# Two attention stages as one run of units, with the projections of neighbouring blocks between them

**Profile.** One profiled execution on the slowest core, in us unless ns is written; L12 is line 12 of the kernel. 1 busy time (PEld: TensorE's weight loads), 2 busy tenths in 40 slices (PEclk: granted clock), 3 DMA queues, 4 the chain that ended last, 5 costly groups with the idle time before them and its releaser, 6 DMA issues. The chain is left out here.

```text
span 4789.0 us, 59229 instructions
## 1 busy us (share of the span) xinstructions
PE 4375.6 (91%) x21136; PEld 3380.3 (71%) x21136; DVE 2473.8 (52%) x5865; ACT 1370.6 (29%) x2348; POOL 343.4 (7%) x140
## 2 busy tenths in 40 slices
PE   6787887889999999999999997999999985999999
PEld 3566676668888888888888885555555543888887
DVE  2676565868666666666666634444333332222222
ACT  2343343323121212121212113333333322333332
POOL 2988000000000000000000000000000000000000
PEclk8888999889999999999999999999999997999999
DMA  5444113637465656565555653101111129300100
GB/s 198 182 174 156 61 42 118 225 110 271 158 204 166 197 173 192 178 186 184 180 180 165 204 160 103 36 29 35 37 37 37 37 95 345 154 26 26 53 26 35
DMA packets 193458, 619.34 MB, mean 129 GB/s; under 512 B 55460, under 2 KB 56484, under 8 KB 159500
## 3 DMA queue, kind: packets, MB, share of 16 engines
q1 hardware_dynamic: 187244, 558.46, 34.9%
q0 software_dynamic: 3744, 50.33, 2.7%
q10 hardware_dynamic: 2304, 8.39, 0.4%
HBM read 505.70 MB, written 111.43 MB: 129 GB/s over the span
## 5 line engine op out<-in xcount | busy, mean ns | idle before, releaser
L321 PE MATMUL ff_work<-ff_xnT_s,ff_w_s 128*128 128x512 f32 x4608 | 1099.0, 392 | 2.1 <-issue 1.4
L321 PEld LDWEIGHTS ff_work<-ff_xnT_s,ff_w_s 128*128 128x128 f32 x4608 | 871.5, 189 | 184.6 <-issue 2.2
L321 PE MATMUL ff_acc<-ff_w_s,ff_hid_s 128*128 128x512 f32 x3072 | 762.4, 397 | 0.0
L321 PEld LDWEIGHTS ff_acc<-ff_w_s,ff_hid_s 128*128 128x128 f32 x3072 | 574.0, 190 | 117.4
L1371 DVE TENSOR_TENSOR ff_hid_s<-ff_hid,ff_hid_s 128x512 fp32r<-128x512 f32 x256 | 176.9, 691 | 613.3 <-ACT ff_hid_s L1283 612.3
L841 DVE TENSOR_REDUCE at_mx<-at_score 128x4 f32<-128x616 f32 x256 | 204.3, 798 | 401.8 <-PE at_score L691 392.9
L321 PE MATMUL ff_acc<-ff_wcon,ff_room 128*128 128x512 f32 x1536 | 368.6, 390 | 0.0
L321 PE MATMUL ff_work<-ff_room,ff_wexp 128*128 128x512 f32 x1536 | 366.4, 389 | 1.6 <-DVE ff_room L1729 1.6
L1739 DVE TENSOR_TENSOR ff_room<-ff_act,ff_room 128x512 fp32r<-128x512 f32 x128 | 88.7, 693 | 499.5 <-ACT ff_room L1706 499.5
L321 PEld LDWEIGHTS ff_work<-ff_room,ff_wexp 128*128 128x128 f32 x1536 | 288.2, 188 | 61.8 <-issue 2.0
L321 PEld LDWEIGHTS ff_acc<-ff_wcon,ff_room 128*128 128x128 f32 x1536 | 287.7, 188 | 59.5
(11 more groups left out here) (175 smaller groups left out, 5250.6 us busy)
## 6 DMA issues: line engine op xcount, KB each, us to landing
ff_w_s<-scratch_w1s SPq DMA_DIRECT2D x112, 1024.0 KB, 4.9
ff_w_s<-scratch_w2s SPq DMA_DIRECT2D x224, 512.0 KB, 3.8
ff_w_s<-scratch_w1s SPq DMA_DIRECT2D x112, 512.0 KB, 4.1
at_bw<-in_up_w POOLq DMA_DIRECT2D x11, 2048.0 KB, 7.8
at_bw<-in_down_w POOLq DMA_DIRECT2D x11, 2048.0 KB, 7.5
ff_xin<-scratch_x SPq DMA_DIRECT2D x17, 1024.0 KB, 6.4
scratch_x<-at_xres SPq DMA_DIRECT2D x16, 1024.0 KB, 4.5
scratch_w1s<-ff_w_s SPq DMA_DIRECT2D x16, 1024.0 KB, 4.9
```

The source lines that it names most:

```text
L321: last = pe.matmul(out, lhsT(x), rhs(y), start=start and k == 0, stop=stop and k == 2)
```

**Timings so far.**

- time, median of 3 runs: 4793.29 us (4791.19 to 4797.65)
- the profiled execution: 4790.82 us, its span 4789.0 us
- TensorE (PE) busy: 4375.6 us, 91% of the span
- VectorE (DVE) busy: 2473.8 us, 52%
- ScalarE (ACT) busy: 1370.6 us, 29%
- GpSimd (POOL) busy: 343.4 us, 7%
- mean granted TensorE clock: 0.961 of full speed

**Computes.**

```python
def _L0_xattn_ref(queries, keys, values, w_q, b_q, w_k, b_k, w_v, b_v, w_o, b_o):
    q = _split_heads(queries @ w_q.T + b_q)          # 16 heads of 32
    k = _split_heads(keys @ w_k.T + b_k)
    v = _split_heads(values @ w_v.T + b_v)
    scores = jnp.einsum('bhqd,bhkd->bhqk', q, k) / jnp.sqrt(jnp.asarray(D_K, q.dtype))
    attn = jnp.einsum('bhqk,bhkd->bhqd', jax.nn.softmax(scores, axis=-1), v)
    return merged(attn) @ w_o.T + b_o
...
def _L1_xattn_ref(x, context, w_kv, w_q, w_out1, w_out2, gamma):
    k, v = jnp.split(context @ w_kv, 2, axis=-1)      # 16 heads of 64
    q = _split_heads(x @ w_q)
    dots = jnp.einsum('bhid,bhjd->bhij', q, k) * scale
    out = merged(jnp.einsum('bhij,bhjd->bhid', jax.nn.softmax(dots, axis=-1), v))
    out = jax.nn.relu(out @ w_out1) @ w_out2
    return layernorm(out) * gamma
...
x = x + _L0_xattn_ref(_layernorm(x), ctx, ctx, ...)
x = x + _L0_ffn_ref(_layernorm(x), ...)
x = x + _L1_xattn_ref(_layernorm(x), ctx, ...)
x = x + _L1_ffn_ref(_layernorm(x), ...)
```

**Patch.** The units of all 8 blocks form one run of 128 units (group by group, four tiles in each). A table `FILLS` puts pieces of other work between them: the output projection of the block before, the transposes and the q projection of the block behind. Everything is unrolled over the blocks, keys and values are loaded once for each batch instead of for each block, and the layernorm is written in place. The exponential reads the scores in PSUM itself, with the negated maximum as its bias, one instruction for each head; the subtraction on VectorE goes away. Layer 1's projections become split products of three fp32r matmuls: their weights are split once at the start, and the activations at each drain (a high part on ScalarE, a low part on VectorE). The stages get cleanup scopes of their own. The diff, cut to its core (load and store code, and the drains' bookkeeping, are left out):

```diff
...
+FILLS = (
+    {1: [("ot", -1, 3)], 3: [("out", -1, 0)], 4: [("out", -1, 1)], 5: [("out", -1, 2)], 6: [("out", -1, 3)],
+     7: [("ot", 0, 0)], 8: [("xt", 1, 0), ("xt", 1, 1)], 9: [("xt", 1, 2), ("xt", 1, 3)], 10: [("ot", 0, 1)],
+     11: [("q", 1, 0)], 12: [("q", 1, 1)], 13: [("q", 1, 2)], 14: [("ot", 0, 2)], 15: [("q", 1, 3)]},
+    {0: [("q", 0, 7)], 1: [("ot", -1, 6), ("ot", -1, 7)],
+     2: [("r1", -1, 0)], 3: [("r1", -1, 1)], 4: [("r1", -1, 2)], 5: [("r1", -1, 3)],
+     6: [("out", -1, 0)], 7: [("out", -1, 1)], 8: [("out", -1, 2)], 9: [("out", -1, 3), ("ot", 0, 0)],
+     10: [("xt", 1, 0), ("xt", 1, 1), ("ot", 0, 1)], 11: [("xt", 1, 2), ("xt", 1, 3), ("ot", 0, 2)],
+     12: [("q", 1, 0), ("q", 1, 1), ("ot", 0, 3)], 13: [("q", 1, 2), ("q", 1, 3)],
+     14: [("q", 1, 4), ("q", 1, 5), ("ot", 0, 4)], 15: [("q", 1, 6), ("ot", 0, 5)]},
+)
+ROWS_AT = (3, 5)
+Y_AT = 10
...
+    first = [("xt", 0, c) for c in range(DC)] + [("q", 0, f) for f in range(FT - layer)]
+    order = list(first)
+    for b in range(BLOCKS + 1):
+        for k in range(SLOTS):
+            order += fills(b, k)
+            if 0 < b * UNITS + k <= ALL:
+                order.append(("pv", 0, b * UNITS + k - 1))
+    at = {what: n for n, what in enumerate(order)}
...
-            wq = sb("wq", [P, DC, HEADS * dk])
-            wo = sb("wo", [P, FT, D])
-            xnT = sb("xnT", [P, DC, BLOCK])
...
+        wq_s = sb("wq_s", [P, 2, DC, HEADS * dk], F32R)
+        wo_s = sb("wo_s", [P, 2, FT, D], F32R)
+        xnT_s = sb("xnT_s", [P, 2, DC, BLOCK], F32R)
+        oT_s = sb("oT_s", [P, 2, FT, BLOCK], F32R)
...
+        probs = [sb(f"probs{i}", [P, GH, CTX]) for i in range(3)]
...
+            raws = [(qT[:, 2 * c:2 * c + 2, :], wq_s[:, :, c, :]) for c in range(DC)]
+            thirds = [y[:, 0:2, :], y[:, 2:4, :], xres[:, :, :]]
+            raws += [(thirds[k % 3], wo_s[:, :, 2 * k:2 * k + 2, :]) for k in range(4)]
+            raws += [(thirds[(k + 4) % 3], w2_s[:, :, 2 * k:2 * k + 2, :]) for k in range(2)]
...
+        score = [ps(f"score{i}", [P, 2, 512]) for i in range(2)]
+        head_at = lambda j: (j // 2, j % 2) if layer == 0 else (j % 2, j // 2)
+        pt = ps("pt", [P, 2, 512])
+        acc = [ps(f"acc{i}", [P, 512]) for i in range(2)]
...
+                def take(what):
+                    n = at[what]
+                    if n >= 2:
+                        kind, b, i = order[n - 2]
+                        name, each = emptied[kind]
+                        pe.wait_ge(z[name], b * each + i + 1)
+                    return bank_of(what)
...
+                def q(b, f):
+                    pe.wait_ge(z["xt_low"], (b + 1) * DC)
+                    if b == 0:
+                        pe.wait_ge(z["w_low"], AT_ONCE)
+                    bank = take(("q", b, f))
                     for c in range(DC):
+                        last = split_product(pe, bank[:, :], lambda x: wq_s[:, x, c, f * P:(f + 1) * P],
+                                             lambda y: xnT_s[:, y, c, :], c == 0, c == DC - 1)
+                    last.then_inc(z["q"], 1)
...
+                def r1(b, f):
+                    pe.wait_ge(z["ot_low"], (b + 1) * FT)
+                    pe.wait_ge(z["w_low"], 8)
+                    bank = take(("r1", b, f))
...
+                        last = split_product(pe, bank[:, :], lambda x: wo_s[:, x, c, f * P:(f + 1) * P],
+                                             lambda y: oT_s[:, y, c, :], c == 0, c == FT - 1)
+                    last.then_inc(z["r1"], 1)
...
+                def scores(u):
+                    b, g, t = place(u)
+                    pe.wait_ge(z["q_done"], b * FT + (g + 1) * CG)
+                    pe.wait_ge(z["k_loaded" if b < BLOCKS // BATCH else f"k_again{g}"], 16)
+                    if u >= 2:
+                        pe.wait_ge(z["exp_done"], (u - 1) * GH)
+                    for f in range(g * CG, (g + 1) * CG):
+                        for r in range(2):
+                            rows, spot = slice(64 * r, 64 * (r + 1)), f % CG
+                            last = pe.matmul(score[u % 2][:, r, spot * CTX:(spot + PAIR[layer]) * CTX],
+                                             qT[rows, f, t * P:(t + 1) * P], kz[rows, f, :, :], start=True, stop=True)
+                    last.then_inc(z["scored"], 1)
...
+                def turn(u):
+                    pe.wait_ge(z["exp_done"], (u + 1) * GH)
+                    if u >= 1:
+                        pe.wait_ge(z["pt_copied"], u * 2)
...
+                for kind, b, i in first:
+                    does[kind](b, i)
+                scores(0)
+                scores(1)
+                for b in range(BLOCKS + 1):
+                    for k in range(SLOTS):
+                        u = b * UNITS + k
+                        if u + 2 < ALL:
+                            scores(u + 2)
+                        for kind, block_, i in fills(b, k):
+                            does[kind](block_, i)
+                        if u < ALL:
+                            turn(u)
+                        if 0 < u <= ALL:
+                            weigh(u - 1)
...
+                def exponential(u):
+                    act.wait_ge(z["top_ready"], u + 1)
+                    for j in range(GH):
+                        r, spot = head_at(j)
+                        act.activation(probs[u % 3][:, j, :], score[u % 2][:, r, spot * CTX:(spot + 1) * CTX], ACT.Exp,
+                                       bias=mx[:, u % 2, 2 * r + spot:2 * r + spot + 1]).then_inc(z["exp_done"], 1)
+                def copy_turned(u):
+                    act.wait_ge(z["pt"], u + 1)
+                    act.copy(ptS[u % 2][:, 0:GH, :], pt[:, 0, :].rearrange("p (j k) -> p j k", j=GH)).then_inc(z["pt_copied"], 1)
+                    act.copy(ptS[u % 2][0:GH * REM, GH, :], pt[0:GH * REM, 1, 0:P]).then_inc(z["pt_copied"], 1)
...
-                    for u in range(UNITS + 2):
-                        if u >= 2:
-                            n = u - 2
-                            act.wait_ge(pt.full(n), pt.fillings(it, n))
-                            act.copy(ptS[n % 2][:, 0:GH, :], pt.buf(n)[:, 0, :].rearrange("p (j k) -> p j k", j=GH)).then_inc(pt.free(n), 1)
-                            act.copy(ptS[n % 2][0:GH * REM, GH, :], pt.buf(n)[0:GH * REM, 1, 0:P]).then_inc(pt.free(n), 1)
-                        if u < UNITS:
-                            act.wait_ge(score.free(u), score.emptied_by(it, u))
-                            p = probs[u % 4]
-                            act.activation(p[:, :, :], p[:, :, :], ACT.Exp).then_inc(z["exp_done"], 1)
...
+                for b in range(BLOCKS + 1):
+                    for k in range(SLOTS):
+                        u = b * UNITS + k
+                        if b + 1 < BLOCKS and k == ROWS_AT[layer] + 1:
+                            deviations_of(b + 1)
+                        if layer and b and k == Y_AT:
+                            act.wait_ge(z["y_var"], b * TILES)
+                            act.activation(bstd[:, :], bmv[:, :, 1], ACT.Sqrt, bias=eps[:, :]).then_inc(z["y_std"], 1)
+                        if u + 2 < ALL:
+                            exponential(u + 2)
+                        if b == 0:
+                            for r in RAW_AT.get(k, []):
+                                raw_high(r)
+                        for what in fills(b, k):
+                            drain(*what)
+                        if u < ALL:
+                            copy_turned(u)
...
-                    def shift(u):
-                        m = mx[:, u % 2, :]
-                        sc = score.buf(u)[:, :, 0:2 * CTX]
-                        dve.wait_ge(score.full(u), score.fillings(it, u))
-                        st.give(dve.tensor_reduce(m.rearrange("p (a b) -> p a b", a=2),
-                                                  sc.rearrange("p a (b k) -> p a b k", b=2), AX.X, ALU.max))
-                        dve.wait_ge(st.sem, st.level())
-                        out = by_bank(probs[u % 4][:, :, :])
-                        top = m.rearrange("p (a b) -> p a b", a=2).unsqueeze(3).broadcast_to([P, 2, 2, CTX])
-                        dve.tensor_tensor(out, sc.rearrange("p a (b k) -> p a b k", b=2), top,
-                                          ALU.subtract).then_inc(score.free(u), 1)
...
+                    elif kind == "ot":
+                        dve.wait_ge(z["ot_high"], b * FT + i + 1)
+                        dve.tensor_tensor(oT_s[:, 1, i, :], bank[:, :], oT_s[:, 0, i, :].bitcast(F32),
+                                          ALU.subtract).then_inc(z["ot_low"], 1)
+                    elif kind == "r1":
+                        dve.wait_ge(z["r1_high"], b * DC + i + 1)
+                        dve.scalar_tensor_tensor(out=rT_s[:, 1, i, :], in0=bank[:, :], scalar=0.0, in1=rT_s[:, 0, i, :].bitcast(F32),
...
+                def scale_outputs(b):
+                    dve.wait_ge(z["y_std"], b + 1)
```

(200 more changed lines are left out.)

348 lines of the change are left out of this document (102 added, 246 removed).

**Outcome.** The edit hardly moved the run time (-0.29%).

The changed kernel takes 4778.16 us (4761.87 to 4782.53), the one before in the same comparison 4790.44 us: ratio 0.9971, 95% interval 0.9959 to 0.9983. It is faster by 0.3%, not by the 4.7% forecast.

A forecast was written before the change was run, and what follows sets the result against it. The prediction took TensorE to bound both attention stages and summed 100 + 50 + 90 - 15 = 225 us of gain from 4793 us, giving 4568 us, range 4490 to 4650 us.

The forecast's parts named there:

- 100 forecast: Attention 0: 90 us less idle time at block seams plus 10 us for a clock that falls less often.
- 125 forecast: Attention 1: 50 us less idle time plus 90 us from split products, minus 15 us for weight splitting and cleanup scopes.
- TensorE bounds both stages: Both attention stages: TensorE busy 302.3 of 360 us in attention 0's window, 278.6 of 300 us in attention 1's.
- The idle time at block seams should mostly go: Attention 0: projection pieces between units remove most seam idle time, 110 us less 20 us of new waits, leaving 90.
- its 110 us: Attention 0: idle time taken as 16% of about 690 us, before giving 20 us back as new waits.
- 50 us less idle time in layer 1: Attention 1: idle time is 7% of about 1000 us, 70 us, of which 50 were counted as gain.
- stays off the path "on average": ScalarE per unit: 1.2 us of exponentials, 2.1 us with copies, against a block of at least 70 us over 16 units.
- 90 us from three fp32r passes in place of plain fp32: Layer 1's 640 products: each 0.150 us shorter, 96 us in all, of which 90 were counted.
- 0.716 us: Layer 1's projections: forecast TensorE time of one split product, against 0.866 us for a plain fp32 one.
- A clock that falls less often, 10 us: Attention 0: 10 us more gain, added to the 90 us of idle time, from fewer falls of the clock.
- Against it 15 us, for splitting weights and the cleanup scopes: Cost of splitting layer 1's weights before its first block and of extra cleanup scopes, about 15 us.
- The strongest rival, 2.1 us of ScalarE exposed in each unit: Score buffers held too long in 256 units, 540 us, giving about 5108 us; chance of any slowdown 0.03.

**Why the prediction was wrong.**

The forecast was 4568 us, a gain of 225 us; the measured gain is 12 us. The main cause is that the idle time at the block seams was not removed but replaced. In the traces VectorE and ScalarE run their instructions in program order, and the new program puts every unit's maximum and exponentials, and every drain of a projection (the copy that empties a PSUM bank), into one line with longer work. TensorE, with only two banks for these pieces, then waits inside the blocks. In layer 1 this is shown by order alone (a slot is one unit with the pieces put beside it, 16 to a block): with the drains of two slots put ahead of the exponentials the changed kernel took 4732 us instead of 4778, and with the output scaling moved two slots later as well 4725 us. In layer 0 GpSimd adds to it: it builds matrices for a later stage until 468 us, and with this work left out of both kernels the change gained 57 us (4734.93 to 4678.05), not 12.

Of the 213 us that are missing, attention 0 has about 114 (100 forecast, 14 us longer measured) and attention 1 about 102 (125 forecast, 23 measured); the other stages gained 2 us. The runs account for 51 us by order and for 45 by GpSimd; the rest below is read from the traces.

- **TensorE bounds both stages: right.** In slots with a projection between the units TensorE has almost no gap, and a slot without one still takes 2.45 us, as before the change.
- **"The idle time at block seams should mostly go", 90 us in layer 0: the step that failed first.** The stage's idle time fell by 13 us (115 to 102 us). One part is a reading error. The forecast took 16% of the stage as idle at seams, from a window that ran to 840 us and so held the stage's end and the start of the next. That its 110 us come near the 115 measured over the stage is luck: three of the first four blocks, beside GpSimd, idled 20 to 24 us each. A block that GpSimd leaves alone took 78.2 us with 9.5 us idle, and takes 72.0 to 72.4 now with under 5 us idle, unless the clock falls in it. That is 6 us a block, 48 for eight, and about 23 go back at the stage's two ends: without GpSimd's work attention 0 became 25 us shorter (622.3 to 597.4 us).
- **GpSimd's work was not in the sum at all.** With it attention 0 became 14 us longer instead of 25 shorter, 39 us of the miss. The scaling of rows on VectorE takes 0.54 us alone and up to 9.8 us beside GpSimd's elementwise passes. Both kernels pay for that, about 55 us before the change (4790.44 to 4734.93 us without this work) and 100 after it (4778.16 to 4678.05). Before the change it stood behind a block's last unit, and now it stands ahead of the next unit's maximum, so that ScalarE idled for 16 us and TensorE for 10.6 us in one such place. The addition of two SBUF operands went from 0.68 to 3.59 us mean, the one with a PSUM operand stayed at 0.69 us, and with GpSimd's 22 loads kept but its arithmetic gone the time was 4689 us, so it is not the loads. The Trainium skill, "SBUF — State Buffer", section "Who interferes with whom", says that VectorE's scaling, where it runs in a two-port mode, contends with GpSimd, and its additions with both inputs in SBUF with GpSimd's reads, and that the one that issues first "gets the shared pair for the whole instruction". By that rule, the trace agrees on which of the three instructions are slowed.
- **50 us less idle time in layer 1: wrong in sign.** It rose by 50 us (88 to 138 us), 20 of them in the six inner blocks and 30 outside them. In each block of 119.5 us TensorE waited about 10 us in the two slots where the next block's rows are transposed, for a drain behind exponentials, table loads and output scaling; before the change TensorE idled 9.4 us a block in all, now 12.7. The forecast compared ScalarE's busy time per unit with the block's length and concluded that it stays off the path "on average". The average was right (its 2.1 us a unit measured 1.23 + 0.88 us, with some luck: an exponential took 0.39 us, not 0.29, but neighbours overlap), but a wait is set by what stands ahead in the queue at that moment.
- **90 us from three fp32r passes in place of plain fp32: right, slightly large.** 640 products went from 0.866 to 0.739 us, 81 us. The forecast's 0.716 us came from the feed-forward stage, where the granted clock was 0.98.
- **A clock that falls less often, 10 us: wrong in sign.** The granted clock stood at the lower of its two levels (1.2 instead of 2.4 GHz) for 121 us of attention 0 before and 195 after, and for 41 and 148 us of attention 1. In attention 0 the cost is measured: the same 3448 matmuls kept TensorE busy for 27 us more. In attention 1 TensorE was busy for 80 us more at the lower level; at the rate of attention 0 (27 us for 61 such us) that is about 36 us, an estimate, part of which is already in the 0.739 us above. The falls come with the waits: before, there was one of 3.4 us a block in attention 1, at the seam; after, two or three, most of them at the new waits; with both waits of 3.5 and 6.4 us cut to 1.5 us, four of six blocks had none.
- **Against it 15 us, for splitting weights and the cleanup scopes (which end each stage by itself): the term was too small.** The scope in front of attention 1 cost under 1 us: its first load starts 5.0 us after the last store, and 4.3 us before the change. The splits stand in the same queues: in the first block TensorE waited 11.9 us for eight copies on ScalarE, six of them behind a split or a table load. The largest part are the ends of the long run of units: attention 1 took 14 us more than eight block periods before, 45 after.
- **The strongest rival, 2.1 us of ScalarE exposed in each unit:** it did not happen. Between pieces of projection the unit's chain hides. What happened was the same mechanism in two slots of 16.

Each exponential took 0.392 us, and four in a row 1.23 us. The Trainium skill, "ScalarE: Activation LUTs", section "What ACT_TABLE_LOAD costs", gives an activation with a bias operand 280 ns + 0.833 ns an element, and 93 ns of overlap between neighbours, which makes an estimated 0.41 us for one of 154 elements and 1.35 us for four in a row. By that rule, the trace agrees for one; four in a row took 0.12 us less than this estimate, and the measured time stands.

What stays open: layer 0's slots with transposed rows show the same wait (about 2 us, once or twice a block), and there the order was not tried. How much the ends of the stages could give back was not tried either, nor the loss to the clock by itself.

**What to carry to other kernels.**

A gap at a seam is removed only if the filler's whole chain, its drains on the other engines too, is free at that time: for each piece put between, write down what stands ahead of its drain in each in-order queue, and put drains that free a bank ahead of work that is needed two units later. Before counting idle time as gain, take it from one period of the loop, away from stage ends, and look for another engine whose work stretches VectorE's instructions during that time, as GpSimd's did here. A chain that was harmless at a seam is not harmless inside a pipeline.

**What the runs showed of the hardware.**

- One VectorE instruction can lose more than one GpSimd instruction's time: a scaling of 128x512 took up to 9.8 us, against 0.54 alone, and spanned two of GpSimd's passes, which took 4.5 us each.
- Falls of the granted clock went with short waits of TensorE: with waits of 3.5 and 6.4 us, 12 us apart, it stood at the lower level for 10 to 17 us in a block of 119.5 us; with waits of 1.5 us in the same places four of six blocks had no such time. The length of a fall did not follow the wait alone: in attention 0 of the changed kernel three blocks each had a wait of 2.0 us with a fall beside it, and the falls lasted 3.4, 3.4 and 17.1 us.
